# Gated expert rows added into the output by indirect DMAs, in place of a table of expert rows that is read back and summed

## The edit

The table `y_rows` is gone. The rows `h` are stored to the output before the expert loop. DVE works out the gates among the first tiles of the loop; 24 matmuls with the one-hot matrices that sort the pairs bring each gate to its row of its tile (`gsum`, from two float16 parts). DVE multiplies the result of each tile by its row's gate as it takes it out of PSUM, and POOL adds the rows to the output by an indirect DMA with an add. Each add waits until the one before has landed; two tiles can hold the same token. The loads, the scaling and the sums at the end are gone. One piece of DVE's work on the weights (`weights_low` of the last job) now comes after the copy of the third tile's transposes, PE waits for it only after the first two tiles' first products, and DVE's loop is written out.

```diff
-            for k in range(4):
-                sp.wait_ge(s_scattered[k], 16 * len(range(k, NS, 4)))
             for b in range(B):
-                for k in range(2):
-                    r0 = k * NTOK + b * CT * P
-                    sp.dma_start(yt[k][:, b * CT:(b + 1) * CT, :], y_dram[r0:r0 + CT * P, :].rearrange("(c p) d -> p c d", p=P)).then_inc(s_y_loaded[k][b], 16)
-            for b in range(B):
-                sp.wait_ge(s_sum_ready, (b + 1) * CT)
-                sp.dma_start(out[b].rearrange("(c p) d -> p c d", p=P), h[:, b * CT:(b + 1) * CT, :]).then_inc(s_out_done, 16)
-            sp.wait_ge(s_out_done, 16 * B)
+                sp.dma_start(out_rows[b * CT * P:(b + 1) * CT * P, :].rearrange("(c p) d -> p c d", p=P), h[:, b * CT:(b + 1) * CT, :]).then_inc(s_h_stored, 16)
+            sp.wait_ge(s_summed, 16 * NS)
...
-            def scatter(i):
+            def add_rows(i):
                 pool.wait_ge(s_y_ready, i + 1)
-                pool.indirect_dma_start(y_dram, bass.IndirectOffsetOnAxis(ap=dst_row[:, i:i + 1], axis=0), ye[:, i % 4, :], None,
-                                        bounds_check=2 * NTOK - 1, oob_is_err=False).then_inc(s_scattered[i % 4], 16)
+                if i:
+                    pool.wait_ge(s_summed, 16 * i)
+                else:
+                    pool.wait_ge(s_h_stored, 64)
+                pool.indirect_dma_start(out_rows, bass.IndirectOffsetOnAxis(ap=tok_row[:, i:i + 1], axis=0), ye[:, i % 4, :], None,
+                                        bounds_check=NTOK - 1, oob_is_err=False, compute_op=ALU.add).then_inc(s_summed, 16)
 
             pool.wait_ge(s_rank_mm, 1)
             pool.wait_ge(s_xg_clear, 1)
             for k in range(2):
                 pool.wait_ge(s_x2_stored[k], 16 * B // 2)
-            pool.wait_ge(s_rows_ready, 2)
+            pool.wait_ge(s_rows_ready, 1)
             for i in range(4):
                 gather(i)
             for i in range(NS + 3):
                 if i + 4 < NSP:
                     gather(i + 4)
                 if i >= 3:
-                    scatter(i - 3)
+                    add_rows(i - 3)
...
+            def gates():
+                pe.wait_ge(s_gate_ready, 1)
+                for n in range(2 * T):
+                    mm = pe.matmul(bank[5][:, 256:256 + 2 * NSP], cola[:, n, :], colb[:, n, :, :].rearrange("p v j -> p (v j)"), start=(n == 0), stop=(n == 2 * T - 1))
+                mm.then_inc(s_gate_mm, 1)
+
+            pe.wait_ge(s_w_low, len(jobs) - 1)
+            pe.wait_ge(s_expert_ready, 1)
+
+            w = weights(0, LEAD)
+            rows_t(0, 0, 0, first=True)
+            up(0, 0, w[0], first=True)
+            rows_t(1, 1, 0, first=True)
+            up(1, 1, w[1], first=True)
+            rows_t(2, 2, 0)
+            gates()
+            act_t(0, 0, first=True)
             pe.wait_ge(s_w_low, len(jobs))
-            pe.wait_ge(s_expert_ready, 1)
-
-            rows_t(0, 0, 0, first=True)
-            rows_t(1, 1, 0, first=True)
-            w = weights(0, LEAD)
-            up(0, 0, w[0], first=True)
-            rows_t(2, 2, 0)
-            up(1, 1, w[1], first=True)
-            act_t(0, 0, first=True)
             for i in range(LAG, LEAD):
                 rows_t(i + 1, (i + 1) % 4, (i + 1) // 4)
                 up(i, i % 4, w[i])
...
-            act.wait_ge(s_gate_ready, 2)
-            for b in range(B):
-                act.wait_ge(s_y_loaded[0][b], 16)
-                for t in range(b * CT, (b + 1) * CT):
-                    act.activation(yt[0][:, t, :], yt[0][:, t, :], ACT.Copy, scale=gate[:, 0, t:t + 1]).then_inc(s_first_scaled, 1)
...
-            dve.tensor_scalar(dst_row[:], src[:, 2, :], -float(P + 1), None, ALU.add).then_inc(s_rows_ready, 1)
-            link(dve.tensor_scalar(src[:, 3, :], src[:, 2, :], float(NTOK + P + 1), -float(NTOK), ALU.is_ge, ALU.mult))
-            link(dve.tensor_tensor(src[:, 3, :], src[:, 3, :], src[:, 2, :], ALU.add))
-            dve.tensor_scalar(tok_row[:], src[:, 3, :], -float(P + 1), None, ALU.add).then_inc(s_rows_ready, 1)
+            dve.tensor_scalar(tok_row[:], src[:, 2, :], -float(P + 1), None, ALU.add).then_inc(s_rows_ready, 1)
...
-            weights_low(len(jobs) - 1)
+
+            def taken():
+
+                n1 = after(dve.tensor_tensor(ls, sel[:, 0, :, :], ex, ALU.mult))
+                n2 = after(dve.tensor_tensor(tmp, sel[:, 1, :, :], ex, ALU.mult))
+                dve.wait_ge(s_step, n1)
+                n1 = after(dve.tensor_reduce(e1, ls, AX_X, ALU.add))
+                dve.wait_ge(s_step, n2)
+                n2 = after(dve.tensor_reduce(e2, tmp, AX_X, ALU.add))
+                dve.wait_ge(s_imp_mm, 1)
+                link(dve.tensor_reduce(imp[:], bank[5][:, 0:T * E].rearrange("p (t e) -> p e t", e=E), AX_X, ALU.add))
+                link(dve.tensor_scalar(imp[:], imp[:], 0.1, 0.91, ALU.mult, ALU.add))
+
+            def importance():
+
+                n1 = after(dve.tensor_tensor(ls, sel[:, 0, :, :], be(imp[:]), ALU.mult))
+                n2 = after(dve.tensor_tensor(tmp, sel[:, 1, :, :], be(imp[:]), ALU.mult))
+                dve.wait_ge(s_step, n1)
+                n1 = after(dve.tensor_reduce(b1, ls, AX_X, ALU.add))
+                dve.wait_ge(s_step, n2)
+                link(dve.tensor_reduce(b2, tmp, AX_X, ALU.add))
+
+            def gates():
+
+                n1 = after(dve.tensor_tensor(e1, e1, b2, ALU.mult))
+                n2 = after(dve.tensor_tensor(e2, e2, b1, ALU.mult))
+                dve.wait_ge(s_step, n2)
+                link(dve.tensor_tensor(z, e1, e2, ALU.add))
+                link(dve.reciprocal(rs, z))
+                n1 = after(dve.scalar_tensor_tensor(out=gate[:, 0, :], in0=e1, scalar=GS, in1=rs, op0=ALU.mult, op1=ALU.mult))
+                n2 = after(dve.scalar_tensor_tensor(out=gate[:, 1, :], in0=e2, scalar=GS, in1=rs, op0=ALU.mult, op1=ALU.mult))
+                dve.wait_ge(s_step, n2)
+                by_choice = gate[:].rearrange("p k t -> p (k t)")
+                link(dve.tensor_copy(gate2[:, :, 0], by_choice))
+                link(dve.tensor_tensor(gate2[:, :, 1], by_choice, gate2[:, :, 0], ALU.subtract))
+                dve.tensor_tensor(colb, cole.unsqueeze(2).broadcast_to([P, 2 * T, 2, NSP]), gate2[:].unsqueeze(3).broadcast_to([P, 2 * T, 2, NSP]), ALU.mult).then_inc(s_gate_ready, 1)
+
+            def gate_rows():
+                dve.wait_ge(s_gate_mm, 1)
+                link(dve.tensor_copy(gsum[:], bank[5][:, 256:256 + NSP]))
+                dve.tensor_tensor(gsum[:], bank[5][:, 256 + NSP:256 + 2 * NSP], gsum[:], ALU.add).then_inc(s_gsum_ready, 1)
+                dve.wait_ge(s_gsum_ready, 1)
 
 
             def rows_t(i, k, first=False):
...
                     dve.wait_ge(s_down_mm, i - 1)
                 dve.tensor_copy(actT[:, k, 1, :], bank[7][:, 0:FI // 2].bitcast(F16)).then_inc(s_actT_low, 1)
 
-            def result(i, k, rnd=None):
+            def result(i, k):
                 dve.wait_ge(s_down_mm, i + 1)
-                if rnd is not None:
-                    dve.wait_ge(s_scattered[k], 16 * rnd)
-                dve.tensor_scalar(ye[:, k, :], bank[4 + k % 2][:, 0:D], 1.0 / WS, None, ALU.mult).then_inc(s_y_ready, 1)
-
+                if i >= 4:
+                    dve.wait_ge(s_summed, 16 * (i - 3))
+                dve.tensor_scalar(ye[:, k, :], bank[4 + k % 2][:, 0:D], gsum[:, i:i + 1], 1.0 / (WS * GS), ALU.mult, ALU.mult).then_inc(s_y_ready, 1)
+
+            taken()
             rows_t(0, 0, first=True)
+            importance()
+            gates()
             rows_t(1, 1, first=True)
-            dve.wait_ge(s_imp_mm, 1)
-            dve.tensor_reduce(imp[:], bank[5][:, 0:T * E].rearrange("p (t e) -> p e t", e=E), AX_X, ALU.add).then_inc(s_imp_ready, 1)
             low(0, 0, first=True)
             rows_t(2, 0)
+            weights_low(len(jobs) - 1)
             low_t(0, 0, first=True)
             low(1, 1, first=True)
-            for i in range(2, LEAD):
-                rows_t(i + 1, (i + 1) % 2)
+            gate_rows()
+            for i in range(2, NS):
+                if i + 1 < NSP:
+                    rows_t(i + 1, (i + 1) % 2)
                 low_t(i - 1, (i - 1) % 2, first=(i < 3))
                 low(i, i % 2)
-                result(i - 2, (i - 2) % 4, rnd=(i - 2) // 4 or None)
-            with dve.Fori(0, (NS - LEAD) // 4) as j:
-                for k in range(LEAD, LEAD + 4):
-                    i = 4 * j + k
-                    rows_t(i + 1, (k + 1) % 2)
-                    low_t(i - 1, (k - 1) % 2)
-                    low(i, k % 2)
-                    result(i - 2, (k - 2) % 4, rnd=j + (k - 2) // 4)
+                result(i - 2, (i - 2) % 4)
             low_t(NS - 1, (NS - 1) % 2)
             for i in range(NS - 2, NS):
-                result(i, i % 4, rnd=i // 4)
-
-
-            dve.wait_ge(s_imp_ready, 1)
-            link(dve.tensor_scalar(imp[:], imp[:], 0.1, 0.91, ALU.mult, ALU.add))
```

(43 more changed lines are left out.)

## The computation

```python
def _L0_ffn_ref(hidden_states, router_w, w1, w2):
    probs = softmax(flat @ router_w.T)                  # 8 experts
    topk_probs, topk_idx = top_k(probs, 2)
    importance = probs.sum(axis=0)
    running = 1 + 0.1 * (importance - 1) + 0.01
    balanced = topk_probs / running[topk_idx]
    balanced = balanced / balanced.sum(axis=-1)         # the two gates of a token
    h = silu(einsum('th,eih->tei', flat, w1))           # 192 -> 512
    outs = einsum('tei,ehi->teh', h, w2)                # 512 -> 192
    return (outs[topk_idx] * balanced[..., None]).sum(axis=1)
...
h = h + _L0_ffn_ref(_layernorm(h), router_w, w1, w2)
```

## Where the time went without the edit

| | before |
|---|---|
| time, median of 3 runs | 336.05 us (331.73 to 341.4) |
| profiled execution: its own time / span in the profile | 331.75 us / 330.0 us |
| PE / DVE / ACT / POOL busy | 238.5 / 214.6 / 179.4 / 117.9 us |
| chain that ended last, by engine | PE 39%, DVE 25%, ACT 13%, issue 9%, DMA 6% |
| mean granted clock of TensorE | 0.881 of full |
| moved by DMA | 18.99 MB |

### Its profile

One profiled execution on the slowest core, in us unless ns is written; L12 is line 12 of the kernel. 1 busy time (PEld: TensorE's weight loads), 2 busy tenths in 40 slices (PEclk: granted clock), 3 DMA queues, 4 the chain that ended last, 5 costly groups with the idle time before them and its releaser, 6 DMA issues.

```text
span 330.0 us, 7252 instructions
## 1 busy us (share of the span) xinstructions
PE 238.5 (72%) x2351; PEld 167.5 (51%) x2352; DVE 214.6 (65%) x656; ACT 179.4 (54%) x419; POOL 117.9 (36%) x150
## 2 busy tenths in 40 slices
PE   4868953766664977979698952996979888788600
PEld 3255552444342755756486731574756656566400
DVE  2285987899986477878867996444455444555546
ACT  1455251578779889898923630544445533545222
POOL 4000042254530422223110415465556666574400
PEclk9999977699995779899955995799999999999965
DMA  6990005000000002200010211211120111110066
GB/s 196 310 218 7 3 0 191 1 3 1 0 3 0 2 2 98 66 34 2 2 39 0 73 36 36 59 51 46 47 61 28 47 60 40 39 36 31 5 197 232
DMA packets 13390, 18.99 MB, mean 58 GB/s; under 512 B 3452, under 2 KB 11139, under 8 KB 12851
## 3 DMA queue, kind: packets, MB, share of 16 engines
q1 hardware_dynamic: 10018, 13.90, 13.8%
q0 software_dynamic: 3024, 4.73, 4.8%
q10 hardware_dynamic: 320, 0.01, 0.1%
HBM read 14.69 MB, written 5.41 MB: 61 GB/s over the span
## 4 chain that ended last, share of the span: by engine, by line
PE 39%; DVE 25%; ACT 13%; issue 9%; DMA 6%; SPq 4%; another core or an unknown queue 2%; POOL 1%; DVEq 0%; POOLq 0%; ACTq 0%
PE bank L973 4%; PE bank L988 3%; PE bank L958 3%; DMA qk<-in_w1b 3%; PE bank L986 3%; PE bank L987 3%; DVE third_place L1411 2%; PE bank L891 2%; PE bank L944 2%; PE bank L962 2%; PE bank L961 2%; PE bank L960 2%; PE bank L959 2%; ACT at_half L1139 2%
## 5 line engine op out<-in xcount | busy, mean ns | idle before, releaser
L1224 ACT ACTIVATE qk<-bank 128x512 f32<-128x512 f32 x31 | 18.5, 597 | 61.5 <-PE bank L962 37.0
L565 POOL DMA_INDIRECT y_rows<-qk,dst_row x31 | 34.5, 1112 | 34.1 <-DVE qk L1776 19.3
L560 POOL DMA_INDIRECT qk<-x_rows,tok_row x32 | 33.7, 1053 | 21.0 <-DVE tok_row L1736 9.4
L986 PE MATMUL bank<-wx,qk 128*128 x124 | 30.5, 246 | 0.6 <-DVE qk L1770 0.5
L987 PE MATMUL bank<-wx,qk 128*128 x124 | 30.5, 246 | 0.4 <-issue 0.4
L988 PE MATMUL bank<-wx,qk 128*128 x124 | 30.5, 246 | 0.0
L1461 DVE SCALAR_TENSOR_TENSOR at_half<-bank,at_half 128x384 f16<-128x384 f32 x48 | 25.1, 550 | 5.5 <-ACT at_half L1139 5.2
L1764 DVE TENSOR_TENSOR qk<-qk 128x512 f16<-128x512 f32 x31 | 21.7, 701 | 9.9 <-ACT qk L1225 8.3
L1776 DVE TENSOR_SCALAR qk<-bank 128x192 f32<-128x192 f32 x31 | 10.9, 353 | 24.7 <-remote 13.6
L1770 DVE COPY qk<-bank 128x512 f16<-128x512 f16 x31 | 13.1, 422 | 17.7 <-PE bank L973 10.6
L1139 ACT ACTIVATE at_half<-bank 128x384 f16<-128x384 f32 x48 | 21.3, 508 | 4.1 <-PE bank L791 4.1
(11 more groups left out here) (322 smaller groups left out, 714.0 us busy)
## 6 DMA issues: line engine op xcount, KB each, us to landing
early<-in_w SPq DMA_DIRECT2D x4, 768.0 KB, 4.5
qk<-in_w1a SPq DMA_DIRECT2D x2, 1024.0 KB, 5.6
qk<-in_w1b SPq DMA_DIRECT2D x4, 512.0 KB, 10.0
x_rows<-xr SPq DMA_DIRECT2D x4, 288.0 KB, 2.3
v<-y_rows SPq DMA_DIRECT2D x4, 288.0 KB, 4.7
qk<-y_rows SPq DMA_DIRECT2D x4, 288.0 KB, 5.3
out<-hr SPq DMA_DIRECT2D x4, 288.0 KB, 2.7
at_half<-in_wq SPq DMA_DIRECT2D x1, 704.0 KB
```

Of the source, the lines that this page charges most:

```text
L560: pool.indirect_dma_start(xg[:, i % 4, :], None, x2_dram, bass.IndirectOffsetOnAxis(ap=tok_row[:, i:i + 1], axis=0), bounds_check=NTOK - 1 ...
L565: pool.indirect_dma_start(y_dram, bass.IndirectOffsetOnAxis(ap=dst_row[:, i:i + 1], axis=0), ye[:, i % 4, :], None, bounds_check=2 * NTOK ...
L986: pe.matmul(o_, actT[:, k, 0, c], w[:, W2H + d:W2H + d + D], start=(m == 0), stop=False)
L1224: act.activation(act32[:, k, :], bank[2 + k][:, :], ACT.Silu, scale=1.0 / WS).then_inc(s_act_ready, 1)
```

## Forecast, written ahead of the run

The prediction took the expert loop, 3.45 us a tile, to set the pace, with adds keeping up at 3.4 us. Start +3 us and tail -10 us gave -7 us on 336.05: 329 us, range 320 to 352.

## Measured

Change in run time: +7.6%.

The changed kernel takes 358.54 us (median of 10 runs, 355.65 to 361.7) against 334.95 us before in the same comparison: 1.076 times the time, 95% interval 1.070 to 1.081. It is slower. The profiled execution took 356.65 us, with a span of 354.9 us against 330.0 us.

The account below looks back on a forecast made before the run.

Parts of the forecast that it names:

- the risk: In the expert loop: each add waits for the one before to land, estimated at 3.4 us a round.
- the strongest way to the other side: In the chain of adds: an add takes 4 us or more, 31 rounds end at 349 us; slower had chance 0.35.
- a round of an add at 3.4 us: In the chain of adds on POOL: 3.1 us for an add plus 0.3 us to wake POOL, so adds keep up.
- the landing: From an add's issue to its landing: 3.1 us, estimated from a scatter's 2.17 us and a gather's 3.01 us.
- waking POOL: On POOL between one add's landing and the next add: 0.3 us a round.
- the loop's 3.45 us: Expert loop over PE, ACT and DVE: 107.1 us for 31 tiles, 3.45 us a tile.
- Issuing: On POOL: 1.11 us spent issuing either a scatter or a gather.
- The start: Among the first tiles: gate chain, one-hot product and 24 short matmuls added, priced at 3 us on the path.
- The tail: Behind the last result: 18 us of scatter landing, loads, scaling, sums and store, to shrink by about 10 us.

## Afterwards

### Why the prediction was wrong

The forecast was 329 us, faster; 358.5 us were measured, above its range. The mechanism that decided the time stood in the prediction, as the risk and as the strongest way to the other side; its size was wrong.

**The main cause.** Each add waits for the landing of the one before, and a round of this chain takes longer than the expert loop needs for a tile. In the changed kernel 30 rounds took 130.4 us, 4.35 us each, against 97.7 us, 3.26 us each, between the first and last scatter of the kernel before: 32.7 us more. With the adds spread over four arrays, so that none waits for the one before, the same 31 adds began 3.03 us apart on the mean and the kernel took 319.0 us, 0.956 of the kernel before (0.945 to 0.968), where the changed kernel takes 1.076. The order of the tiles agrees: from the eighth add of the changed kernel on, each began 11 to 14 us after its own result was done. TensorE's granted clock is no rival: from 225 to 302 us it was 0.98 of full in the changed kernel and 1.00 before.

**The step that failed: a round of an add at 3.4 us.** The prediction put 3.1 us to the landing and 0.3 us to waking POOL, and so found the chain level with the loop's 3.45 us. A round of adds that move rows measured 4.4 us: 0.46 us more to the landing and 0.55 us more to waking. The three sizes, of which the first is part of the second:

- Issuing: the prediction took the 1.11 us of a scatter. An add takes POOL 1.59 us.
- The landing: 3.1 us was built on a scatter that landed 2.17 us after its issue began and a gather that took 3.01 us. That scatter was the last one, of an empty tile: a window of 3.7 us around it shows 0 GB/s. With plain writes in the place of the adds, a write with rows landed after 2.25 to 2.36 us. An add with rows lands after 3.56 us, 0.57 us of the difference in issuing and about 0.7 us behind it.
- Waking: 0.3 us is POOL's gap between two DMAs that it issues back to back, with nothing to wait for. From a landing to the next issue it took about 0.85 us, with adds and with writes. In the trace of before one could have read it: a result ended at 239.92 us, and its scatter began 0.80 us later, at 240.72 us.

The window around that last scatter (the last column is GB/s), and the result and the scatter from the timelines of DVE and POOL, all of the kernel before:
```profile
311.50:315.20 3.70, 0.23 (x3) 0.02 (x1) 3.02 (x14) 0.00 (x0) 2.02 (x2) 1.00 0.02 0
```
```profile
239.56 0.36 DVE L1776 TENSOR_SCALAR qk<-bank 128x192 f32<-128x192 f32 x1 [2.03 <-remote]
240.72 1.02 POOL L565 DMA_INDIRECT y_rows<-qk,dst_row  x1 [2.04 <-PE bank L944]
```

The loop's side was a little off too. The 3.45 us divided by 31 all the time from the transposes at 204.68 us, which are the second tile's, to the last result, and so took in the wait for the first result; from scatter to scatter the loop of before kept 3.26 us.

**What makes up the round.** Most of it is there without the rows: adds that move nothing, kept in the chain, still took 3.53 us a round with no gather between them and 3.60 us with one. What lies above the loop's own pace comes more from the rows: with empty adds the kernel took 340.6 us (one run), 9 us more than the kernel before on that chip, while the changed kernel lost 24 us to the kernel before in its own comparison. A chain of plain writes came to 3.1 to 3.3 us a round and the kernel to 328.67 us, no slower than the 331.2 us of the kernel before on that chip (one run). So the wait alone did not cost the 8%, nor did the adds alone: both are needed, a chain and an operation long enough to outlast the loop's round.

The Trainium skill, "DMA: Bandwidth & Descriptors", section "Anatomy of one DMA — SWDGE (gpsimd) path", fits a DMA that POOL issues at 2.0 us plus its bytes at 436 GB/s. For a tile of 98,304 bytes the estimate by that page is 2.23 us, and the chained plain writes, 2.25 to 2.36 us, agree; gathers of as many bytes, at 2.6 to 3.0 us, and an add, at 3.56 us, lie above it, and the measurement decides. The Trainium skill, "Collectives: The Full Stack", section "The bandwidth ceiling: the fold count and why AG ≠ RS ≠ AR", says of the add in a reduce-scatter that it needs two source reads, with a descriptor for each. The trace agrees only that an add is more than a write: 6000 packets instead of 3024 on the software queue, for the same 4.73 MB, and as many when the adds move no rows.

**What the prediction had right, and what was luck.** The start was put at 3 us and measured 2.3 us (the first add at 217.53 us against the first scatter at 215.24 us). The tail was to shrink by 10 us, and from the beginning of the last scatter or add it did, by 10.1 us: 17.1 us stood behind the last scatter's beginning, 6.98 us stand behind the last add's. Together with the 32.7 us in the middle that makes 2.3 + 32.7 - 10.1 = 24.9 us, the whole difference of the spans. But the 10 us came out by luck. The prediction counted from the last result and had the last add land 6 to 8 us behind it; it landed 14.0 us behind it (336.6 to 350.6 us), since three results stood waiting for their adds, and then POOL took 4 us to close, a term that the prediction did not have. From the last result to the end it took 18.3 us, where it had taken 17.9 us before.

The way to the other side, rounds of 4 us or more with slower issuing, was the case that came. Its 349 us was short by about what the difference between 4.0 and 4.35 us a round makes, some 11 us over 31 rounds.

**Where the gain went.** The loads and sums at the end are gone, and the first results come 2.7 us apart, but the waits between adds outweigh both. With the adds spread over four arrays, and their sum left out, the change was worth 12 us on that chip (319.0 against 331.2 us). The four result buffers let the loop run ahead of the adds only for the first tiles; from about 240 us on it goes at their pace.

### What to carry to other kernels

Before work is put into a chain in which each DMA waits for the last, price one whole round of it (issue, landing with real rows, and the engine's time from a landing to its next issue) and compare that with the pace of the loop: here 4.4 us against 3.3. Read landings from transfers that carry data, since the last one of a padded loop may be empty, and read the time to wake from a place where the engine really waited. Adds that go in turn to a few separate arrays need not wait for the add before; here POOL's issuing was then the limit, though their sum, left out here, would have to be paid.

### What the runs showed of the hardware that was not expected

An indirect DMA whose rows all lie outside the target still takes most of the time of one that moves rows: 2.68 us against 3.56 us for an add, 2.12 us against 2.25 to 2.36 us for a write. And POOL needs its own time to close after its last indirect DMA. The closing instruction of the changed kernel on POOL's queue (duration min/median/max in ns, first and last start in us):
```profile
L66 POOLq DRAIN  x1: 6988/6988/6988, 347.7 to 347.7; - x1
```
The last add had landed at about 350.6 us, but the program ended with this drain, at 354.7 us. The kernel before has the same drain, 6475 ns from 312.7 us on, hidden behind the loads and sums. With plain writes in place of the adds it took 6423 ns from 320.3 us on, again 4 us behind the last landing (322.6 to 326.7 us). So these kernels, which end on an indirect DMA, show about 4 us behind its landing that the kernel before does not.
